# Last attention of a vision tower: ScalarE copies the projections ahead of another tile's exponent

**Profile.** How to read it: one execution, slowest core, us unless ns; L and a number is a source line. 1 busy time by engine, 2 the same in 40 slices (tenths; PEclk the granted TensorE clock), 3 DMA queues, 4 the chain that set the end, 5 groups by cost and what they waited for, 6 DMA issues and landing times.

```text
span 1133.8 us, 17717 instructions
## 1 busy us (share of the span) xinstructions
PE 858.1 (76%) x5418; PEld 683.6 (60%) x5419; DVE 483.5 (43%) x1489; ACT 298.0 (26%) x653; POOL 343.8 (30%) x520
## 2 busy tenths in 40 slices
PE   5887885079999598986998998896204999999600
PEld 4666663047788377764686777776202887788500
DVE  3664664201111479874566556664400111111155
ACT  1222221023232145442333333331000323232100
POOL 0443342500000444421445445442275000000174
PEclk9998997569999669886657668855555999999955
DMA  7436700111110423100000000000021111111033
GB/s 235 147 105 182 230 21 9 49 29 38 41 35 28 140 68 99 53 2 1 1 1 1 1 1 1 1 1 1 10 74 43 36 36 38 38 35 35 30 84 77
DMA packets 42594, 58.29 MB, mean 51 GB/s; under 512 B 5406, under 2 KB 34318, under 8 KB 42396
## 3 DMA queue, kind: packets, MB, share of 16 engines
q1 hardware_dynamic: 35196, 44.68, 13.4%
q0 software_dynamic: 4800, 9.59, 2.8%
q10 hardware_dynamic: 2528, 3.12, 1.0%
HBM read 36.07 MB, written 18.19 MB: 48 GB/s over the span
## 4 chain that ended last, share of the span: by engine, by line
PE 65%; DVE 11%; POOL 10%; issue 7%; ACT 3%; DMA 2%; ACTq 2%; SPq 0%; POOLq 0%; DVEq 0%
PE banks L829 15%; PE banks L847 10%; POOL tokens_by_expert L756 4%; PE banks L1378 4%; PE banks L838 4%; PE banks L357 3%; POOL scratch L1922 3%; PE banks L1462 3%; PE banks L368 3%; PE banks L1003 2%; PE banks L1405 2%; ACTq L498 2%; PE banks L1407 2%; PE banks L1488 2%; PE banks L1449 1%
## 5 line engine op out<-in xcount | busy, mean ns | idle before, releaser
L829 PE MATMUL banks<-w_sb,scratch 96*128 x480 | 174.8, 508 | 0.7 <-ACT scratch L859 0.4
L887 DVE TENSOR_TENSOR scratch<-banks,rows_sb 128x192 f32<-128x192 f32 x60 | 21.5, 358 | 261.3 <-PE banks L847 261.3
L847 PEld LDWEIGHTS banks<-w_sb,scratch 128*128 128x128 f32 x720 | 120.1, 190 | 17.8 <-issue 2.4
L847 PE MATMUL banks<-w_sb,scratch 128*128 x720 | 127.0, 326 | 1.6 <-DVE scratch L879 1.6
L829 PEld LDWEIGHTS banks<-w_sb,scratch 96*128 96x128 f32 x480 | 90.7, 199 | 53.9 <-issue 8.8
L1922 POOL DMA_INDIRECT scratch<-results_by_expert,slot_of x34 | 33.8, 996 | 213.5 <-DMA results_by_expert<-scratch 204.0
L821 PE MATMUL banks<-consts_sb,scratch 128*96 128x128 f32 x120 | 24.4, 287 | 80.2 <-DMA scratch<-tokens_by_expert 79.1
L864 ACT ACTIVATE scratch<-banks 128x768 f32<-128x768 f32 x60 | 48.7, 811 | 132.9 <-PE banks L829 132.9
L473 ACT ACTIVATE scratch<-banks 96x256 f32<-96x256 f32 (+3 forms) x117 | 42.0, 371 | 139.0 <-PE banks L363 71.7
L1558 ACT ACTIVATE scratch<-banks 96x256 f32<-96x256 f32 (+6 forms) x105 | 41.1, 396 | 135.9 <-PE banks L1364 47.2
L879 DVE COPY scratch<-banks 128x384 f32<-128x384 f32 x60 | 33.5, 558 | 99.2 <-PE banks L838 97.1
(11 more groups left out here) (257 smaller groups left out, 1616.0 us busy)
## 6 DMA issues: line engine op xcount, KB each, us to landing
w_sb<-in_w SPq DMA_DIRECT2D x24, 576.0 KB
scratch<-in_x_feat SPq DMA_DIRECT2D x16, 384.0 KB, 3.2
scratch<-tokens_by_expert SPq DMA_DIRECT2D x60, 96.0 KB, 1.9
results_by_expert<-scratch SPq DMA_DIRECT2D x60, 96.0 KB, 1.6
tokens_by_expert<-zero SPq DMA_DIRECT2D x4, 864.0 KB, 4.3
scratch<-scratch ACTq DMA_DIRECT2D x16, 168.0 KB, 2.4
tokens_by_expert<-zero SPq DMA_DIRECT2D x1, 2304.0 KB, 10.7
rows_sb<-in_rows SPq DMA_DIRECT2D x1, 1539.0 KB
```

Source lines behind the costliest of these rows:

```text
L829: mm = pe.matmul(PS[:, 2 + b, 0:HALF], XGT[k2][0:KC[c], c], W1[0:KC[c], c, bass.ds(e, 1), b * HALF:(b + 1) * HALF] .rearrange("p a f -> p ...
L847: mm = pe.matmul(PS[:, 6, 0:D], HIDT[k2][:, k], W2[:, bass.ds(e, 1), k].rearrange("p a d -> p (a d)"), start=k == 0, stop=k == FFK - 1)
```

**Old kernel.**

- profiled execution: 1135.57 us, span 1133.8 us
- granted TensorE clock, mean: 0.795
- busy: TensorE, VectorE, ScalarE, GpSimd: 858.1, 483.5, 298.0, 343.8 us
- last attention: about 530 to 780 us of the span
- clock and TensorE's busy time, 650 to 680 us: 0.67, 27.78 us
- projections by features (L1378), 272 matmuls: 55.0 us; idle ahead of them, ended by ScalarE's copy, 12.5 us
- ScalarE's copies of this attention (L1558), 105: 41.1 us, 396 ns each

**Computes.**

```python
h = tokens(x)                                   # patches @ W, class token in front
h = h + attn0(layernorm(h)); h = h + experts0(layernorm(h)); h = h + attn1(layernorm(h))
src = layernorm(h)
Q, K, V = (src @ Wq.T + bq), (src @ Wk.T + bk), (src @ Wv.T + bv)      # (B, T, H, hd)
logits = einsum('bqhd,bkhd->bhqk', Q, K) * scale
logits = gamma * (logits - mean) / (sqrt(var) + 1e-5)                  # over the keys
probs = softmax(logits)
attn = einsum('bhqk,bkhd->bqhd', probs, V) @ Wo.T + bo
x = layernorm(src + attn)
# then a gate over 4 experts, the two best of them, and a last layernorm
```

**Patch.** In `ORDER_Z` the entry `("exp", 4)` moves behind `("qkv", 2)`. ScalarE now does the three copies of tile i - 2 and then the exponent of tile i - 4. `qkv` keeps its place among the stages of the other engines, and their work and waits are the same.

```diff
-        ORDER_Z = [("norm", 1), ("norm2", 6), ("square", 3), ("exp", 4), ("qkv", 2), ("oT", 5), ("stats", 0),
+        ORDER_Z = [("norm", 1), ("norm2", 6), ("square", 3), ("qkv", 2), ("exp", 4), ("oT", 5), ("stats", 0),
                    ("scored", 3), ("centre", 2), ("pT", 4), ("own", 4), ("cls", 3), ("kept", 2), ("root", 3),
                    ("vrep", 2), ("x2T", 6), ("pv", 4), ("oproj", 5), ("mask", 2), ("logits", 6), ("scale", 3),
                    ("xT", 1), ("scores", 2)]
```

**Effect.** New time over old: 1.0267, so slower.

The changed kernel takes 1165.56 us (median of four runs, 1156.68 to 1170.52) against 1134.24 us (four runs beside them, 1131.5 to 1137.26). The ratio is 1.0267, 95% interval 1.0188 to 1.0345. Four more runs of the changed kernel, beside seven of the kernel before on another chip, gave 1170.36 us against 1132.89, 1.0325 (1.0274 to 1.0377). The profiled execution took 1170.12 us, span 1168.3 us.

What follows compares the result with a forecast made beforehand. The prediction took TensorE to bound this attention at two clock speeds, with VectorE setting the pace at full clock. Late exponents, +7.7 us, and gains at the clock's fall, -3.5, made about +4 us: 1138 us, from 1129 to 1145.

Steps and rivals of the forecast that it cites:

- The late exponent at half clock: Ahead of the transposes of the probabilities: exponent behind the query copy makes them 1.1 us late a tile, on 7 tiles.
- Earlier queries bring nothing at full clock: Query matmuls lose a 1.97 us wait, but the value replication starts when it did, after VectorE's copy of transposed probabilities.
- The sum: Over 17 tiles: 7 at half clock, +1.1 us each, 7 at the clock's fall, -0.5 each, others nothing: about +4 us.
- the fall of the clock: Tiles where the clock falls at the queries' old wait: up to 0.5 us won each, taken for 7 tiles.
- its two terms: Late exponents at half clock, +7.7 us, and gains where the clock falls at the old wait, -3.5 us.
- The way to the other side: Removed waits or a clock staying high longer return 1 us a tile on ten tiles: 1127 us; faster by over 0.3%: 0.18.

**Why the prediction was wrong.**

The main cause of the loss, 1165.56 against 1134.24 us, is TensorE's clock. Put behind the query copy, the exponent comes late, and TensorE idles some 1 us or more in each of 16 tiles ahead of the transposes of the probabilities, 21.2 us in all instead of 4.2. With that gap its clock is at 2.4 GHz for only 28.9 us of the attention's steady part (186 us long) instead of 74.8 (of 155), and the same 5418 matmuls keep it busy 889.9 us instead of 858.1. With the exponent alone put back ahead of the query copy, the kernel took 1135.82 us. With two matmuls of no use put into the gap, and ScalarE's order left as changed, it took 1137.6 us; with the same two behind the wait, 1154.1 us at the fastest and 1173.72 in the median.

From 540 to 800 us, cut to steps of 0.85 us, the time at full clock is 82 us in the kernel before, 33 in the changed one, 93 with the exponent alone put back, 116 with the gap filled, 54 with the same matmuls behind the wait, and 61 in the kernel before with a wait of 0.5 us a tile added at this place.

- **Forecast: slower, 1138 us, within 1129 to 1145.** The direction held. The size missed: about +4 us forecast, +31 us measured, outside the range.
- **The late exponent at half clock, +1.1 us a tile.** The size held. In a tile at half clock the transposes began 1.39 us after the end of the queries (615.97 to 617.36 us in the chain), where before they followed after the 0.43 us of the output transposes. That is 0.96 us late, on TensorE's path. The count did not: it was taken for 7 tiles, and the wait came in 16, also at full clock, where TensorE idled 1.14 and 1.18 us. (The start of the transposes before, given as 578.45 us, is 578.47 in the chain of what ended last and 578.26 in the timeline.)
- **Earlier queries bring nothing at full clock, since VectorE's copy sets the start of the value replication.** This held in the experiment that keeps the early keys. With the early key copy kept and the exponent put ahead of the query copy, the kernel took 1135.82 us, a ratio of 1.0018 (0.9998 to 1.0038). The idle time ahead of the queries went from 12.5 to 0.8 us, and that ahead of the replication rose from 7.0 to 19.7.
- **The sum: 7 tiles at half clock, 7 at the fall of the clock, so about +4 us.** This is the step that failed. It took the stretches of either clock from the trace of before and kept them while it moved TensorE's idle time. They did not stay. Full-clock stretches of 10 to 17 us became 3.4 us, and half-clock stretches that hold the gap lasted 34 us. By idle time alone the change is nearly even, +17.0 us ahead of the transposes against -11.7 and -4.1 elsewhere, +1.2 us in all. That this lies near the forecast's +4.2 is chance: its two terms were +7.7 and -3.5, and both were too small. The missing term is busy time at the lower clock, +31.8 us, which the forecast put at nothing.
- **The way to the other side, a clock that stays high longer because TensorE idles elsewhere, 1127 us.** It named the right variable with the wrong sign. Idling ahead of the transposes cost clock. In the kernel before, with only a wait of about 0.5 us added at that place, the time was 1144.8 us, ratio 1.0109 (1.0061 to 1.0158), while the other two idle times shrank by as much (8.1 us against 7.6) and TensorE was busy 10.5 us longer.

What stays open is the rule by which the clock rises or falls. Idle time alone doesn't decide: before the change a gap of 1.97 us ahead of the queries, itself at full clock, did not end the stretch from 594.3 to 611.4 us, and with the gap filled, 13.7 us of idle time ahead of the transposes were left, 0.3 to 0.74 us a tile in the four waits between 594 and 640 us, all at full clock. Nor does being busy decide: from 546.8 us on the kernel before was busy all of 47.5 us at half clock. In the changed kernel, what goes with the loss is idle time inside the half-clock stretches and just after the clock has risen. Which of the two weighs more was not separated. A part of what the fill gave back is not the gap: the same two matmuls shortened the other matmuls' time by 16.9 us in the kernel before and by 21.8 behind the wait, against 53.9 in the gap (one trace each). How much of the 31 us is the plain 0.96 us a tile isn't separated either: the fill hides that part of the time behind a clock that is higher than in the kernel before (0.77 against 0.68 in 560 to 770 us).

**What to carry to other kernels.**

Where TensorE's granted clock changes between two levels within a stage, don't add up waits and gains over stretches taken from the trace as if they were fixed: ask what the change does to TensorE's gaps, and give the clock a term and a wide range of its own. When a moved wait costs far more than its length, look first whether TensorE's busy time grew with the same count of matmuls. The test is cheap: put work of no use into the gap, ahead of the wait, the same work behind it, and the same work into the kernel that has no gap; compare the busy time of the matmuls that all of them share. In an in-order queue, an instruction that others wait for shouldn't stand behind one that needs a product made just then.

**What the runs showed of the hardware that was not expected.**

- Adding work made a kernel faster: two 128x128 matmuls a tile ahead of a wait, 64 in the profile and 11.7 us of TensorE's time, took it from 1165.56 to 1137.6 us. Behind the wait they did not (1154.1 us at the fastest, 1173.72 in the median).
- In the changed kernel TensorE stayed at 1.2 GHz for 34.1 us in which it was busy 32.98 us, with one gap of 0.98 us; after 13.60 us busy of 13.60 the clock rose. In the kernel before it stayed at 1.2 GHz for 47.5 us without any gap, before the clock rose at 594.3 us.
- A wait of 0.5 us a tile on TensorE cost 12.9 us though its idle time did not grow: its matmuls were busy 10.5 us longer.
- Four runs of one program lay 22.4 us apart (the two matmuls behind the wait, 1154.1 to 1176.49 us), where 25 runs of the kernel before lay within 12.4 us.
